# Attention steps one by one on TensorE in part of the schedule, in a transformer layer of attention and linear map

**Profiler page.** The page is one execution under the profiler, slowest core; times in us unless marked ns, Lnnn a source line. Parts: engine busy times, 40 slices in busy tenths (PEclk is TensorE's granted clock), DMA queues, the critical chain, the costliest instruction groups (busy, mean ns, idle before and its releaser), DMA issues.

```text
span 1307.4 us, 42248 instructions; the slowest of 8 cores (1302.7 to 1307.4 us)
## 1 busy us (share of the span) xinstructions
PE 1152.9 (88%) x15501; PEld 680.2 (52%) x15688; DVE 758.5 (58%) x1547; ACT 1020.5 (78%) x1075; POOL 122.6 (9%) x237
## 2 busy tenths in 40 slices
PE   3899989988898998989999999998989998888984
PEld 2665565655454554555666656554455454445541
DVE  5535547454466667633445555566676675367765
ACT  5688888889987888868877777777888888978860
POOL 2211101011001001000000000011010010000001
PEclk9999999999999999999999999998999999999998
DMA  9556422244323313622021221113213211212110
GB/s 258 110 94 114 100 77 74 66 98 94 84 51 80 91 49 90 147 70 35 23 66 23 57 56 34 35 36 95 63 43 104 84 35 65 66 37 72 66 66 33
DMA packets 86644, 96.13 MB, mean 74 GB/s; under 512 B 53424, under 2 KB 67760, under 8 KB 86448
## 3 DMA queue, kind: packets, MB, share of 16 engines
q1 hardware_dynamic: 73776, 75.58, 18.9%
q0 software_dynamic: 12672, 17.83, 9.6%
HBM read 82.38 MB, written 28.84 MB: 85 GB/s over the span
## 4 chain that ended last, share of the span: by engine, by line
PE 60%; ACT 17%; issue 14%; DVE 5%; DMA 2%; POOL 1%; ACTq 1%; DVEq 0%; POOLq 0%; SPq 0%
ACT pt L786 16%; PE psS L567 15%; PE psO L596 15%; PE psF L680 7%; PE psF L648 7%; PE psF L689 6%; PE psF L625 4%; PE psF L636 3%; PE psS L570 1%; DMA wqb<-wq 1%; PE psF L667 1%; DMA lnxt<-ln_b 1%; DMA xt<-x 1%; PE psO L706 0%; PE psF L657 0%
## 5 line engine op out<-in xcount | busy, mean ns | idle before, releaser
L786 ACT ACTIVATE pt<-psS 128x1024 bf16<-128x1024 f32 x1024 | 982.8, 1025 | 230.1 <-PE psS L570 224.8
L567 PE MATMUL psS<-qf,kfm 64*128 64x256 bf16 x2052 | 354.9, 272 | 75.4 <-ACT pt L786 70.7
L570 PE MATMUL psS<-qf,kfm 64*128 64x256 bf16 x2052 | 359.1, 274 | 0.0
L596 PE MATMUL psO<-vp,pt 128*128 128x65 bf16 x8192 | 346.6, 195 | 0.0
L596 PEld LDWEIGHTS psO<-vp,pt 128*128 128x128 bf16 x8192 | 284.5, 98 | 108.9 <-issue 108.9
L567 PEld LDWEIGHTS psS<-qf,kfm 64*128 64x128 bf16 x2052 | 135.5, 94 | 301.0 <-issue 279.8
L648 PE MATMUL psF<-wvb,lnxt 128*128 128x256 bf16 x1024 | 134.2, 277 | 8.4 <-DMA lnxt<-ln_b 4.2
L570 PEld LDWEIGHTS psS<-qf,kfm 64*128 64x128 bf16 x2052 | 127.9, 94 | 0.0
L680 PE MATMUL psF<-wut,aot 128*128 128x512 bf16 x429 | 111.2, 382 | 4.3 <-DVE ft L882 0.7
L689 PE MATMUL psF<-wft,lnx 128*128 128x512 bf16 x423 | 109.1, 379 | 5.6 <-issue 1.7
L648 PEld LDWEIGHTS psF<-wvb,lnxt 128*128 128x128 bf16 x1024 | 94.5, 99 | 23.0 <-issue 10.2
(11 more groups left out here) (91 smaller groups left out, 854.8 us busy)
## 6 DMA issues: line engine op xcount, KB each, us to landing
xt<-x SPq DMA_DIRECT2D x54, 512.0 KB, 3.9
out<-xt SPq DMA_DIRECT2D x32, 512.0 KB, 2.7
aot<-o_b SPq DMA_DIRECT2D x30, 256.0 KB, 3.3
o_b<-obt SPq DMA_DIRECT2D x56, 128.0 KB, 2.2
wvb<-wv POOLq DMA_DIRECT2D x8, 512.0 KB, 6.1
ln_b<-lnt SPq DMA_DIRECT2D x16, 256.0 KB, 2.3
lnxt<-ln_b SPq DMA_DIRECT2D x16, 256.0 KB, 4.7
wut<-x SPq DMA_DIRECT2D x4, 512.0 KB, 11.2
```

The source lines that it names most:

```text
L567: e.matmul(ps[:, i * 256:(i + 1) * 256], kfm[0:64, k0:k0 + 128], qf[0:64, q0:q0 + 256], start=(i == 0), stop=True, tile_position=(0, 0), s ...
L570: m = e.matmul(ps[:, 512 + i * 256:512 + (i + 1) * 256], kfm[64:128, k0:k0 + 128], qf[64:128, q0:q0 + 256], start=(i == 0), stop=True, til ...
L596: m = e.matmul(ps[:, c0:c0 + 65], p[:, h * 512 + i * 256 + qb * 128: h * 512 + i * 256 + (qb + 1) * 128], vp[:, v0:v0 + 65], start=(kc == ...
L786: e.activation(pt[s % 4][:, :], psS[s % 2][:, :], AF.Exp, scale=SCALE).then_inc(p_exp, 1)
```

**Timings so far.**

| | us |
|---|---|
| time, median of 3 runs (range) | 1311.17 (1310.78 to 1311.89) |
| the profiled execution's own time | 1308.97 |
| its span, slowest core (all cores: 1302.7 to 1307.4) | 1307.4 |
| TensorE matmuls busy | 1152.9 (88%) |
| ScalarE busy | 1020.5 (78%) |
| VectorE busy | 758.5 (58%) |
| values matmuls L596, 8192 | 346.6, 195 ns each |
| matmuls of 512 columns, L680 | 382 ns each |

**Computes.**

```python
# x: (16, 2048, 1024), 16 heads of 64
def attn(x):
    keys    = x @ triu(Wk).T      # reshaped to (b, t, 16, 64)
    queries = x @ tril(Wq).T
    values  = x @ Wv.T
    dot = einsum('bqhs,bkhs->bhqk', queries, keys) * 0.125
    out = einsum('bhqk,bkhs->bqhs', softmax(dot), values)
    return out @ Wu.T + bu
def ffn(x):
    pooled = x.reshape(..., 16, 64).sum(-2)
    return x @ weight.T + pooled @ disha
x = x + layernorm(attn(layernorm(x)))
x = x + layernorm(ffn(layernorm(x)))
```

**Change tried.** The steps below 64 and 512 to 703 stay in pairs (NUN is 64, NST 16). In the other 768 steps TensorE takes the scores of s+2, the values of s and the parts of s, and then goes on to s+1. Timetable, tiles and all other engines' programs are the same.

```diff
         def paired(s):
-            return True
+            return s < 64 or NUN // 2 * NST <= s < NUN // 2 * NST + 192
 
         for s in range(NG):
             if paired(s):
                 if s % 2 == 0:
                     for k in (s + 2, s + 3):
                         if k >= 4:
                             s_step(k)
                     av_step(s)
                     av_step(s + 1)
             else:
                 if s + 2 < NG:
                     s_step(s + 2)
                 av_step(s)
             if not paired(s) or s % 2:
                 for k in ((s - 1, s) if paired(s) else (s,)):
                     for g, lo, hi in tt.fill[k]:
                         group(g, lo, hi)
```

**Predicted.** In the touched steps neither engine was taken as full: ScalarE and TensorE wait for each other because of the pairing. 1311 + 77 (turns) - 85 (waits) = 1303 us, 1283 to 1330 in 8 of 10 cases.

**Effect.** Run time went up by 1.4%.

The kernel after took 1329.28 us (median of 4 executions), the kernel before 1311.53 us beside it: ratio 1.0138, 95% interval 1.0112 to 1.0163. It is slower by 18 us; the forecast was 1303 us. The profiled execution's spans are 1318.8 to 1327.4 us over the cores, at mean granted TensorE clocks of 0.981 to 0.990, as before within 0.007.

The account below looks back on a forecast made before the run.

Parts of the forecast that it names:

- Twice as many alternations, 0.2 us each, 77 us: TensorE, 768 single steps: 384 more alternations between 128-row and 64-row matmuls, 0.1 us per change, add 77 us.
- The waits between the scores of a pair are some 100 us in the touched steps, though the rows show 71 in all: TensorE ahead of second scores: some 250 waits each hide 0.15 us, so 110 us in truth, 100 in touched steps.
- ScalarE needs 1.03 us for an exponential: ScalarE in touched steps: 1.03 us per exponential, 225 us in all waiting for scores, so it is not full.
- About 85 us of these waits should go; what is left are steps with few parts: Single steps: scores of s+2 need an exponential ended a step earlier, removing about 85 us; ScalarE limits steps with few parts.
- The sum of the forecast: Whole kernel: 1311 + 77 - 85 = 1303 us; a small difference of two large estimates, its sign called weak.
- The strongest way to slower: Full-budget steps: paired rounds already run without waits, extra changes cost fully, 55 us of waiting goes: 1333 us; slower overall 0.34.

**Why the prediction was wrong.**

In the loop a step is TensorE's scores, ScalarE's exponential of them and TensorE's values; parts are pieces of all other matmuls, put between. In pairs TensorE takes the scores of two steps, the values of two and the parts of both; singly it takes scores, values and parts of one step, then of the next. The figures below come from a ledger of the 768 changed steps: the time from each matmul's start to the next, less the slot that its columns need.

The main cause of the 18 us: single steps make TensorE change between matmuls on 64 rows (scores) and on 128 rows (values, parts) twice as often. Each change leaves it idle for 95 ns; the ledger has 72 us of such turns before and 144 us after. Another 6 us are the 12 ns by which a run of values lags behind a turn, so the turns cost 78 us more than before, and the waits that single steps take away are worth less than that. With scores on 128 rows, which leaves out half of their columns but keeps their time, the turns were nearly free (1 ns ahead of values), and single steps took 1231 us against 1266 us in pairs: with free turns single steps win by 35 us, with turns of 95 ns they lose by 18 us.

That the delay belongs to the change of rows and not to waiting on a semaphore is also seen within one kernel: it stands at every change between 64 and 128 rows and at none between values and parts, both on 128 rows. This agrees with the Trainium skill, TensorEngine Tiling (Array Packing), section Key Properties: changing the tiling mode, as opposed to the tile, drains TensorE. The traces add the price, 95 ns each way; matmuls on the upper and the lower 64 rows, which change the tile alone, start 3 to 4 ns apart.

The prediction point by point, each step of it in a few words first:

- *Twice as many alternations, 0.2 us each, 77 us.* Right: 384 more of 0.19 us are 72 us, 78 us with the lag behind turns, and a round with five parts took 2.43 us singly against 2.23 us in the pair.
- *The waits between the scores of a pair are some 100 us in the touched steps, though the rows show 71 in all.* Right: 103.0 us, of which 97 went; the 5.8 us left are lag behind turns. A row's idle time begins only at the modelled end of a matmul and so hid a third.
- *ScalarE needs 1.03 us for an exponential.* That is how long one is shown. Exponentials that follow one another start 0.92 us apart, so ScalarE had more room than this; no term of the sum used it.
- *About 85 us of these waits should go; what is left are steps with few parts.* This is the step that failed, in size and above all in what it left out. The sum left 15 us of waiting for ScalarE; the ledger has 24.6 us, all of scores behind values, where a step has few or no parts and the exponential is not over. That is 21.5 us more than in pairs, so 76 us of such waiting went. And the sum had no term for what parts between single steps cost: waits at the first part and among parts rose by 16 us (18.7 to 34.6). Together 97 - 21.5 - 16 = 60 us, where 85 were booked.
- So the ledger reads +72 + 6 for turns, - 97 + 21.5 + 16 for waits and - 2 for the rest: +16.5 us in the changed steps, measured 16.8. (The lag between the first two scores behind a turn doubled as well, by an estimated 384 x 11 ns = 4 us, which the 97 us hide.) The sum of the forecast, +77 - 85 = -8, had its sign from a term that was 25 us too large.
- *The strongest way to slower: full rounds run without a wait already and pay in full, only 55 us of waiting goes, 1333 us.* Its time came near, its reason only in part. Sorting the rounds of two steps by the time of their parts, the mean of 88 rounds with 0.86 us of parts went from 2.21 to 2.28 us and that of 129 with 1.06 us from 2.52 to 2.54 us, not up by the full 0.19 us, as some of them had waited before; 44 light ones with 0.44 us went from 1.97 to 2.03 us. The loss is spread over all kinds of rounds.
- The place of the parts was tested by itself. With scores and values singly but the parts of two steps kept together behind the second, the kernel took 1316 us (ratio to before 1.0050): the same 144 us of turns, 12 us less of waits. With the parts shared evenly between the steps it took 1332 us: waits for ScalarE fell by 9 us, waits at the first part rose by 13 us. Most rows name VectorE for these, emptying one of the two PSUM tiles (`psF`) that the parts write; no run with a third such tile was made, so this share is read from traces and not isolated.

**What to carry to other kernels.**

Count how often TensorE changes between matmuls on 64 rows and on 128; here each change cost about 0.1 us, in pairs and singly alike. So batch work of one kind until the wait that the batch causes costs more than a turn. When a new order removes one wait, give each wait behind it (the other reader of the same tiles, the engine that empties PSUM) a term of its own before the sum: here a removed wait of 97 us gave 60 us. And a forecast that is the difference of two large terms deserves a chance near one half.

**What the runs showed of the hardware that was not expected.**

- The delay between 64-row and 128-row matmuls is nearly the same both ways: 95 ns ahead of values and 96 ns ahead of scores (medians of start-to-start time above the slot), and none between values and parts, which are both on 128 rows. With all on 128 rows the same places showed 0 to 1 ns in the median.
- The first weight load behind such a change is not taken ahead: it is shown 4 ns before its matmul, and some 90 ns after the slot before it has ended. Without a change of rows it starts 28 ns ahead (values to parts) or more.
- The two halves of the array start 3 to 4 ns apart and share one slot: four 64-row matmuls of 256 columns take 0.22 us.
- A run of values has 31 ns from start to start and about 13 ns once per run, worked out from 15 intervals in 480.6 ns for runs of sixteen and 7 in 231 ns for runs of eight. These 13 ns come from the turn ahead of the run too: with scores on 128 rows the same runs took 468 and 219 ns.
